# Column sums of an adjacency mask by one-column products, and the order of the work around them

### Which function is being tuned?

```python
x = x + gnn(_layernorm(x), adj, W_seq, a1, a2, W_out, b_out)
x = x + ffn(_layernorm(x)[None], ...)[0]

def gnn(x, adj, W_seq, a1, a2, W_out, b_out):
    seq = (x @ W_seq).reshape(N, H, DH)
    score1 = jnp.einsum('nhd,d->hn', seq, a1)
    score2 = jnp.einsum('nhd,d->hn', seq, a2)
    scores = score1[:, :, None] + score2[:, None, :]
    scores = jax.nn.leaky_relu(scores, negative_slope=ALPHA)
    scores = scores + (1.0 - adj)[None, :, :] * MASK_VAL
    attn = jax.nn.softmax(scores, axis=-1)
    hidden = jnp.einsum('hij,jhd->ihd', attn, seq).reshape(N, D_IN)
    hidden = hidden @ W_out + b_out
    return jax.nn.elu(hidden)
```

### Which lines change?

Each column sum is now made once, and lands on the partition of its column: a 128 x 128 block of the mask is the weight and one column of ones the moving operand, 16 x 16 products in all. VectorE compares the 128 x 16 sums with zero and multiplies an identity by the flags into 16 diagonal blocks (`find_empty`). Four products of the ones matrix with 512 columns of these diagonals spread the flags over all partitions, and VectorE scales them to bytes and ORs them in as before. The sums stand behind 7 finishes and no longer behind 12; the four spreading products stand behind finishes 8, 8, 10 and 10. VectorE makes the diagonals ahead of head 0's operand, and its low part between fills 1 and 2. ScalarE saves tile t - 1's features ahead of copying tile t + 1's transpose, saves finishes 7 and 8 behind the exponentials and no longer ahead of them, and 11 finishes (no longer 12) ahead of the heads. The transposed weight is loaded ahead of the first quarter of x. A semaphore of VectorE's own reciprocals is replaced by its step counter.

```diff
@@ -18,7 +18,7 @@
 SPREAD_AT, INVERT_AT, ROOT_AT = [3, 7], [4, 8], [3, 7]
 ROWS_GROUP, ROWS_LAG = 4, 1
 FINISH_AFTER = [3, 5, 7, 9, 11, 13, 15]
-SAVED_BEFORE, FINISH_LATE = 9, 12
+SUMS_BEHIND, SAVED_BEFORE, SPREAD_BEHIND, FINISH_LATE = 7, 7, [8, 8, 10, 10], 11
 RING = T
 OVER = 8
 OWN = 4
...
@@ -145,6 +145,8 @@
     a_diag = sb("a_diag", [P, KC, 2 * H], F32)
     ones = sb("ones", [P, P], F8)
     empty = sb("empty", [P, N], U8)
+    no_edge = sb("no_edge", [P, T], F16)
+    empty_diag = sb("empty_diag", [P, T, P], F16)
     b_max = sb("b_max", [P, H], F32)
     b_top = sb("b_top", [P, H], F32)
     ab_all = sb("ab_all", [P, 2, H, T], F32)
...
@@ -201,8 +203,8 @@
             sp.dma_start(x_all[:, part, :], xv[:, part, :]).then_inc(x_in[r], 16)
 
         sp.dma_start(a_rep[:], io["a_rep"]).then_inc(a_in, 16)
+        sp.dma_start(w_seq_t[:], io["w_seq_t"].rearrange("(c p) k -> p c k", p=P)).then_inc(wt_in, 16)
         load_x(0)
-        sp.dma_start(w_seq_t[:], io["w_seq_t"].rearrange("(c p) k -> p c k", p=P)).then_inc(wt_in, 16)
         sp.dma_start(w_seq[:], io["w_seq"].rearrange("(c p) k -> p c k", p=P)).then_inc(w_in, 16)
         for r in range(1, 4):
             load_x(r)
...
@@ -288,18 +290,24 @@
                                   ident[:])
             tr.then_inc(rows_turned, 1)
 
-        def degree(b):
+        def column_sums():
+
+            pe.wait_ge(ones_ready, 1)
+            pe.wait_ge(adj_in, 16 * T)
+            pe.wait_ge(rows_saved, T // ROWS_GROUP)
+            for t in range(T):
+                for j in range(T):
+                    mm = pe.matmul(p_w[0][:, t:t + 1], keep["mask"][:, j, t * P:(t + 1) * P], ones[:, 0:1],
+                                   start=(j == 0), stop=(j == T - 1))
+            mm.then_inc(counted, 1)
+
+        def spread_empty(b):
 
             if b == 0:
-                pe.wait_ge(ones_ready, 1)
-                pe.wait_ge(adj_in, 16 * T)
-                pe.wait_ge(rows_saved, T // ROWS_GROUP)
-            if b >= 2:
-                pe.wait_ge(degree_read, b - 1)
-            for j in range(T):
-                mm = pe.matmul(p_w[b % 2][:], ones[:], keep["mask"][:, j, b * 512:(b + 1) * 512],
-                               start=(j == 0), stop=(j == T - 1))
-            mm.then_inc(counted, 1)
+                pe.wait_ge(diag_made, 2)
+            wait_from(pe, degree_read, b - 1)
+            pe.matmul(p_w[b % 2][:], ones[:], empty_diag[:, b * PER_GROUP:(b + 1) * PER_GROUP, :],
+                      start=True, stop=True).then_inc(spread_out, 1)
 
         pe.wait_ge(wt_in, 16)
         pe.wait_ge(diag_ready, 2)
...
@@ -321,14 +329,14 @@
                 finish(FINISH_AFTER.index(t))
             if t >= ROWS_GROUP and t % ROWS_GROUP == ROWS_LAG:
                 turn_scores(t // ROWS_GROUP - 1)
-        for t in range(len(FINISH_AFTER), FINISH_LATE):
+        turn_scores(T // ROWS_GROUP - 1)
+        for t in range(len(FINISH_AFTER), T):
+            if t == SUMS_BEHIND:
+                column_sums()
             finish(t)
-            if t == len(FINISH_AFTER):
-                turn_scores(T // ROWS_GROUP - 1)
-        for b in range(N // 512):
-            degree(b)
-        for t in range(FINISH_LATE, T):
-            finish(t)
+            for b in range(N // 512):
+                if SPREAD_BEHIND[b] == t:
+                    spread_empty(b)
 
     def save_rest(act, t):
         act.wait_ge(finished, t + 1)
...
@@ -377,12 +385,12 @@
         high(2)
         split_weights(1)
         for t in range(T):
+            if t >= 1:
+                save(t - 1)
             if t + 1 < T:
                 copy_turned(t + 1)
             if t + 3 < T:
                 high(t + 3)
-            if t >= 1:
-                save(t - 1)
             if t >= 1 and t - 1 in FINISH_AFTER:
                 save_rest(act, FINISH_AFTER.index(t - 1))
             if t in ROOT_AT:
...
@@ -418,11 +428,11 @@
         def invert(group):
             lo, hi = group * STATS_GROUP, (group + 1) * STATS_GROUP
             dve.wait_ge(std_ready, group + 1)
-            dve.reciprocal(rstd[:, lo:hi], std[:, lo:hi]).then_inc(rstd_ready, 1)
+            rstd_at.append(dve_step.did(dve.reciprocal(rstd[:, lo:hi], std[:, lo:hi])))
 
         def norm(t):
             q = t % 2
-            dve.wait_ge(rstd_ready, t // STATS_GROUP + 1)
+            dve.wait_ge(dve_step.sem, rstd_at[t // STATS_GROUP])
             wait_from(dve, xn_low, t - 1)
             dve.tensor_scalar(xn_stage[q][:], x_all[:, t, :], mv[:, t, 0:1], rstd[:, t:t + 1],
                               ALU.subtract, ALU.mult).then_inc(normed, 1)
...
@@ -505,13 +515,20 @@
         dve_step.settle(dve, dve.tensor_tensor(z[:], z[:], m[:], ALU.subtract))
         dve.tensor_copy(m[:], b_all).then_inc(factors_in, 1)
 
+    def find_empty(dve):
+
+        dve.wait_ge(counted, 1)
+        dve.tensor_scalar(no_edge[:], p_w[0][:, 0:T], 0.0, None, ALU.is_equal).then_inc(diag_made, 1)
+        dve.wait_ge(diag_made, 1)
+        dve.tensor_tensor(empty_diag[:], keep["ident16"][:].unsqueeze(1).broadcast_to([P, T, P]),
+                          no_edge[:].unsqueeze(2).broadcast_to([P, T, P]), ALU.mult).then_inc(diag_made, 1)
+
     def fill_empty(dve, b):
 
         cols = slice(b * 512, (b + 1) * 512)
         words = slice(b * 128, (b + 1) * 128)
-        dve.wait_ge(counted, b + 1)
-        dve.tensor_scalar(empty[:, cols], p_w[b % 2][:], 0.0, float(TRUE), ALU.is_equal, ALU.mult)\
-           .then_inc(degree_read, 1)
+        dve.wait_ge(spread_out, b + 1)
+        dve.tensor_scalar(empty[:, cols], p_w[b % 2][:], float(TRUE), None, ALU.mult).then_inc(degree_read, 1)
         dve.wait_ge(degree_read, b + 1)
         dve.tensor_tensor(mask_words[:, :, words], mask_words[:, :, words],
                           empty[:].bitcast(I32)[:, words].unsqueeze(1).broadcast_to([P, T, 128]),
...
@@ -767,10 +784,12 @@
             dve.tensor_scalar(own[at % OWN][:], a_row[h % 2][:], keep["neg_b"][:, h * T + j:h * T + j + 1],
                               float(TRUE), ALU.is_gt, ALU.mult).then_inc(compared, 1)
 
+        find_empty(dve)
         operand(0)
-        low_part(0)
         dve.wait_ge(keep["exps_ready"], 4)
         for b in range(N // 512):
+            if b == N // 1024:
+                low_part(0)
             fill_empty(dve, b)
         dve.memset(acc_later[:, LATER_BANKS - 1, 2 * GW:PER_BANK * 2 * GW], 0.0).then_inc(folded, 1)
         for h in range(H):
```

More of the change, by code:

```diff
@@ L173, in attention_operands @@
     v_made = sem("v_made")
-    moments_ready, rstd_ready = sem("moments_ready"), sem("rstd_ready")
+    moments_ready = sem("moments_ready")
     var_ready = sem("var_ready")
@@ L187, in attention_operands @@
     max_all = sem("max_all")
-    counted = sem("counted")
+    counted, diag_made, spread_out = sem("counted"), sem("diag_made"), sem("spread_out")
     dve_step, pool_step = keep["dve_step"], keep["pool_step"]
@@ L402, in vector @@
     def vector(dve):
+        rstd_at = []
         def moments(t):
@@ L520, in fill_empty, with attention_heads @@
             dve.wait_ge(mask_filled, N // 512)
-    return sync, gpsimd, tensor, scalar, vector, save_rest, fill_empty
-def attention_heads(nc, ctx, sem, io, dram, keep, save_rest, fill_empty):
+    return sync, gpsimd, tensor, scalar, vector, save_rest, find_empty, fill_empty
+def attention_heads(nc, ctx, sem, io, dram, keep, save_rest, find_empty, fill_empty):
     sb, ps, _ = make_tools(nc, ctx)
```

### Where does the old version spend its time?

How to read it: one execution, slowest core, us unless ns; L and a number is a source line. 1 busy time by engine, 2 the same in 40 slices (tenths; PEclk the granted TensorE clock), 3 DMA queues, 4 the chain that set the end, 5 groups by cost and what they waited for, 6 DMA issues and landing times.

```text
span 1102.8 us, 33478 instructions
## 1 busy us (share of the span) xinstructions
PE 1043.2 (95%) x14424; PEld 868.0 (79%) x14424; DVE 847.7 (77%) x1455; ACT 689.7 (63%) x728; POOL 120.3 (11%) x179
## 2 busy tenths in 40 slices
PE   4899989999999999997889999999999999999997
PEld 4766989999999999963366778778778777876775
DVE  5649899999999999966878846677667667674564
ACT  3646999999999999935534035556555555553000
POOL 4000000000000000011100012111211211210740
PEclk9999999999999999998989999999999999999999
DMA  9950112231131213138671326777877777777851
GB/s 255 108 143 8 41 40 79 79 79 41 41 79 46 75 41 79 41 68 231 152 229 59 115 78 223 247 242 245 252 228 232 242 235 249 254 241 234 248 171 39
DMA packets 97892, 159.63 MB, mean 145 GB/s; under 512 B 38720, under 2 KB 38720, under 8 KB 95680
## 3 DMA queue, kind: packets, MB, share of 16 engines
q1 hardware_dynamic: 89520, 133.88, 38.7%
q0 software_dynamic: 8224, 23.60, 10.0%
HBM read 140.55 MB, written 21.10 MB: 147 GB/s over the span
## 4 chain that ended last, share of the span: by engine, by line
PE 63%; DVE 17%; ACT 10%; issue 6%; DMA 3%; SPq 1%; DVEq 0%; ACTq 0%
PE p_gate_up L1392 20%; PE p_expert_gate_up L1392 10%; PE p_down L1416 9%; ACT over L657 7%; PE acc_later L864 5%; PE p_expert_down L1392 5%; PE acc_later L867 3%; DVE own L767 3%; DVE pick L787 3%; PE p_b L263 2%; PE p_y L982 2%; PE p_x_turned L1426 2%; DVE pick L792 2%; PE acc_first L864 2%; PE p_w L300 1%
## 5 line engine op out<-in xcount | busy, mean ns | idle before, releaser
L657 ACT ACTIVATE over<-a_row,neg_b 128x2048 int8<-128x2048 f32 x172 | 332.2, 1997 | 0.0
L1392 PE MATMUL p_gate_up<-x_parts,w_shared_parts 128*128 128x256 f16 x2112 | 248.5, 275 | 2.2 <-issue 2.1
L864 PE MATMUL acc_later<-g,pick 128*128 128x132 f16 x2560 | 235.8, 221 | 3.6 <-DVE pick L787 3.4
L1392 PEld LDWEIGHTS p_gate_up<-x_parts,w_shared_parts 128*128 128x128 f16 x2112 | 206.6, 99 | 37.6 <-issue 2.6
L864 PEld LDWEIGHTS acc_later<-g,pick 128*128 128x128 fp8e4 x2560 | 233.1, 99 | 3.9 <-DVE pick L787 3.6
L867 PE MATMUL acc_later<-g,mask 128*128 128x66 f16 x2560 | 235.3, 197 | 0.0
L867 PEld LDWEIGHTS acc_later<-g,mask 128*128 128x128 fp8e4 x2560 | 232.9, 98 | 0.0
L1535 ACT ACTIVATE silu<-p_gate_up 128x256 f32<-128x256 f32 x88 | 33.8, 384 | 185.6 <-PE p_gate_up L1392 185.6
L864 PE MATMUL acc_first<-g,pick 128*128 128x132 f16 x1536 | 144.4, 221 | 3.3 <-DVE pick L787 3.1
L864 PEld LDWEIGHTS acc_first<-g,pick 128*128 128x128 fp8e4 x1536 | 139.6, 99 | 5.7 <-DVE pick L787 4.8
L867 PE MATMUL acc_first<-g,mask 128*128 128x66 f16 x1536 | 143.5, 196 | 0.0
(11 more groups left out here) (197 smaller groups left out, 1285.7 us busy)
## 6 DMA issues: line engine op xcount, KB each, us to landing
w_raw<-in_w_gate_up SPq DMA_DIRECT2D x43, 1024.0 KB, 5.8
w_raw<-in_w_down SPq DMA_DIRECT2D x42, 512.0 KB, 5.6
a_row<-a_rows SPq DMA_DIRECT2D x16, 1024.0 KB, 4.7
y_rows<-y_out SPq DMA_DIRECT2D x40, 256.0 KB, 5.7
w_raw<-in_w_shared SPq DMA_DIRECT2D x11, 768.0 KB, 6.2
x<-in_x SPq DMA_DIRECT2D x8, 1024.0 KB, 7.9
mask<-in_adj_t POOLq DMA_DIRECT2D x16, 256.0 KB, 20.6
xn_rows<-rows SPq DMA_DIRECT2D x16, 256.0 KB, 2.6
```

Of the source, the lines that this page charges most:

```text
L657: act.activation(over[o % OVER][:], a_row[h % 2][:], ACT.Sign, scale=-1.0, bias=keep["neg_b"][:, h * T + j:h * T + j + 1]).then_inc(over_r ...
L864: of_pick = pe.matmul(out, pick[j % RING][:, t * P:(t + 1) * P].bitcast(F8), operands[:, j, 0:2 * GW], start=(j == 0 and r == 0), stop=Fal ...
L1392: mm = pe.matmul(out_ap, lhs(a, c), rhs(b, c), start=(n == 0), stop=(n == 3 * count - 1))
```

### What were the times without the change?

| what | before |
|---|---|
| time, median of 3 runs | 1104.13 us (1098.27 to 1104.85) |
| profiled execution: its own time | 1104.57 us |
| profiled execution: span | 1102.8 us |
| TensorE (PE) busy | 1043.2 us, 95% |
| VectorE (DVE) busy | 847.7 us, 77% |
| ScalarE (ACT) busy | 689.7 us, 63% |
| score products `p_a` begin, end (span time) | 20.2 us, 65.3 us |
| column sums `p_w` L300 | 77.2 to 91.2 us |
| first pick | 94.6 us |
| first product of a head | 98.9 us |

### Did it help?

The kernel now needs 0.64% less time.

| | before | changed |
|---|---|---|
| time, median of 4 runs | 1104.49 us (1098.27 to 1105.92) | 1096.25 us (1094.98 to 1098.11) |
| profiled execution: time, span | 1104.57, 1102.8 us | 1094.98, 1093.2 us |
| last score product begins | 64.27 us | 59.32 us |
| column sums | 77.24 to 91.21 us | 63.57 to 71.12 us |
| first pick | 94.58 us | 90.93 us |

The ratio is 0.9936 with a 95% interval of 0.9917 to 0.9955: 8.2 us by the medians. The two traces differ by 9.6 us: 3.7 up to the copy of the first head's sums, 1.1 from there to the projection, 4.8 behind it.

What follows compares the result with a forecast made beforehand. TensorE was taken to bound the kernel, with a chain setting the order from score products to first picks. Picks 2.4 us sooner plus about 3 us less waiting gave 5.4 us together: 1098.5 us, range 1092 to 1105.

Steps and rivals of the forecast that it cites:

- The save order: Score products, before the column sums: ScalarE's save ahead of the copy removes some 3 of their 5.4 us wait.
- The new sums: Column sums on TensorE: 256 weight loads with one-column products take at most 11.8 us, estimated 8, and start sooner.
- From the sums to the first pick: VectorE after the sums: flags and diagonal 2.8, operand 1.8, four fills 12.2, low part 1.7; 18.5 us, picks near 92.3.
- The strongest rival, the clock: Column sums: TensorE's clock falls to 1.2 GHz, sums take 16 us, remainder products double, picks 5 us later; 1107 us.
- The 3 us from ScalarE's lead in sign rows: TensorE's waits for picks, 3.4 us and smaller ones of 1.5: about 3 go, as ScalarE has more sign rows ready.
- The later stages only shift: Stages after those with a predicted gain: they only move in time, with no further gain or loss.
- The weight loaded first: Start of the kernel: the earlier transposed weight delays the first tokens by as much as it brings; 0 to 0.7 us lost.

### Why was the prediction right in its sum and wrong in its terms?

The prediction said 1098.5 us (1092 to 1105), from terms that add up to 5.4 us less than before; measured were 8.2 us less. The main cause of the gain is ScalarE's new order, in which the save of a tile stands ahead of the next tile's copy. With that line alone moved, the kernel before took 1094.58 us against 1103.01, a ratio of 0.9936 and as much as the full change, and its first pick came 5.7 us earlier; with the line put back, the changed kernel took 1101.47. That the sum came out within the range is luck in part: a gain behind the heads that nobody predicted stood in for one in the heads that didn't come.

- **The save order, put at 3 of the 5.4 us for which the score products waited: too small.** The wait went to 0.3 us, and with the line alone moved the last score product began 5.7 us earlier (64.27 to 58.55) and the first pick as much (94.58 to 88.87). In the changed kernel it began 4.95 us earlier (59.32), although the new order of the loads costs 1.0 at the start.
- **The new sums, put at 8 us: right.** They took 7.55 (63.57 to 71.12), with a pause of 0.68 in them; 138 loads with one-column products took 3.59, so 26 ns a pair. Only a bound of 11.8 had been worked out, and the 8 below it was a guess. The Trainium skill, "TensorE: Matmul & The Clock Gate", section "Back-to-back issue gap", gives about 60 cycles, some 25 ns, as the gap of an isolated product of 1 to 64 columns; the trace agrees, with a weight load to each product.
- **From the sums to the first pick, put at 18.5 us: measured 19.8** (71.12 to 90.93). The flags, the operand, the four fills and the low part took 17.8 of them. Added were 1.36 and 0.68 us in which VectorE waited for the operand's tile and for the first spread flags, both behind remainder products (a tile's last 384 columns), the first of them at half clock (5.85 us for two tiles, 4.06 at full clock). The first pick, put at 92.3 us, came at 90.93: the save's order gave more than these waits took.
- **So the new sums bring nothing where they act.** The prediction's own terms gave them nothing either (3 us from the save, and 2.4 in all at the first pick). From the last score product to the first pick the kernel before and the one with only the save moved need 30.3 us; the five traces with new sums need 31.2 to 32.7. Six microseconds came off TensorE, but they had hidden three fills of 3 us each, and VectorE now does all four in a row.
- **The strongest rival, the clock, came true in its mechanism and not in its price.** It said that one-column products let the clock fall, so that the sums take 16 us and the remainder products behind them twice as long. The clock did fall to 1.2 GHz in the middle of the sums. At that level a pair took 27.9 ns (118 in 3.29 us) and not twice 26, so the sums took 7.55 us. With 32 columns in each product the clock stayed up, and the first pick came just 0.4 us sooner after the start of the sums, as TensorE there stood still for 1.47 us more.
- **The 3 us from ScalarE's lead in sign rows: wrong.** VectorE's picks wait for ScalarE's sign rows (`over`) and TensorE for the picks; with more rows ready, TensorE's waits of 3.4 and 1.5 us were to shrink by 3. The changed kernel did start four sign rows ahead of the first pick, where the kernel before started two. But TensorE's long wait for a pick is 3.3 us, and the smaller ones are 3.9 in sum, as it now begins with the heads 0.8 us behind the first pick and no longer 4.3. These are ScalarE's rows in the changed kernel:

```profile
98.64 11.48 ACT L674 ACTIVATE over<-a_row,neg_b 128x2048 int8<-128x2048 f32 x6
116.07 0.83 ACT L644 ACTIVATE sums<-acc_later 128x792 f32<-128x792 f32 x1 [5.95 <-PE acc_later L886]
```

  The lead is lost in front of one instruction: the copy of the first head's sums stands in ScalarE's order, and ScalarE waited 5.95 us there for TensorE (1.23 before). From the first pick to this copy both kernels took 25.1 us: in the first 9.3 of them VectorE is busy without a gap and TensorE waits for its picks, and in the other 15.9 TensorE's products follow each other. More sign rows shorten neither.
- **"The later stages only shift": they didn't.** The copy of the first head's sums is 3.7 us earlier in the first pair of traces (4.6 in a second pair), but the time is 8.2 us less. From the first projection to the end the kernel before took 619.2 and 617.4 us, the changed one 614.4 and 612.9, and the kernel with only the save moved 614.8. Of the 4.8 us between the first two traces, 1.7 are 24 products near the end of the experts, which ran at half clock in both traces of the kernel before (4.46 us) and at full clock in all six others (2.79); 3.1 lie ahead of the first expert product, in a stretch that differs by 1.2 to 1.8 us between two traces of one kernel. This part was not predicted, and why it goes with the change stays open. It made up for the 3 us that weren't there.
- **The weight loaded first, put at 0 to 0.7 us lost:** the second transposes begin 1.0 us later (20.46 against 19.43 with x first). A loss at the first pick isn't shown: with x first it came at 89.53 us, in the changed kernel's two traces at 90.93 and 89.50.

### What carries over to other kernels?

A short instruction that frees a buffer shouldn't stand behind a long one that nobody waits for yet: one moved line was worth as much as the whole change, which had a redesigned reduction in it. Before a product on the busiest engine is shortened, look at what runs under it on the next engine; here 6 us less of sums uncovered 6 us and more of fills. And a lead built on an engine lasts only to the next instruction in its order that waits for another engine.

### What did the runs show of the hardware?

- The granted clock can fall while weight loads and nearly empty products follow each other. In the second trace of the changed kernel TensorE ran such pairs without a gap from 62.60 to 66.20 us, and the granted clock was 1.00 up to 65 us, 0.96 between 65 and 66, and 0.50 behind it. In 69 to 71 us of the first trace the pairs fill the stretch at 0.50; with 32 columns in place of one it is 1.00. The fall costs these pairs little (27.9 against 26.0 ns), but the products of 384 columns behind them take double the time (320 against 163 ns from start to start).
- Long runs of tiny products can outrun something that the profile lists as "issue". With 32 columns TensorE stood still for 0.67 us after 138 pairs and for 1.47 us after 128 more, 256 instructions later. The Trainium skill, "Runtime: NRT & Kernel Launch", section "Instruction fetch mechanics", says that instructions arrive in blocks of 256. The distance of these pauses agrees with that. So does another thing: in all five traces with the new sums, TensorE goes on 1.27 to 1.34 us behind the end of a 16 KB packet on the instruction queue, at each of the six pauses. That the next block came late is argued from this and not shown. Other transfers aren't needed for it: in the changed kernel the packet ahead of the pause took 0.92 us (65.64 to 66.56) while the DMA engines were 3% busy. The page also says that fetching is hidden behind the issue of instructions; if these pauses are late blocks, the trace doesn't agree, at 13 ns an instruction (3.59 us for 276).
